# The order of score, maximum and value matmuls in the first attention of a two-attention kernel

## Chip, cores and metric

The kernel runs on one core of one Trainium2 chip. The metric is the device time of one launch in microseconds (us); lower is better. TensorE (PE) multiplies, VectorE (DVE), ScalarE (ACT) and GpSimd (POOL) work beside it, and SyncE (SP) issues transfers. Each engine runs its own program in order, and the programs wait for each other through semaphores.

## What is computed

A block with a modulated layer norm ahead of each half: an attention with 16 query heads of 64 on one shared key and value head over 1024 tokens of two sequences, then a second half with a causal attention of its own and a mixture of eight experts. The change touches the first attention alone:

```python
h = _layernorm(x, axis=-1) * (1 + ca) + sa
q = (h @ Wq + bq).reshape(B, S, H, DK)      # H, DK = 16, 64
k = h @ Wk + bk                             # one head for all
v = h @ Wv + bv
scores = jnp.einsum('bshd,btd->bhst', q, k) / np.sqrt(DK)
w = jax.nn.softmax(scores, axis=-1)
out = jnp.einsum('bhst,btd->bshd', w, v).reshape(B, S, H * DV)
x = x + ga * (out @ Wo + bo)
```

All is float32.

## The kernel before, in words

The first attention is cut into 32 units: two sequences, two halves of 512 queries, eight pairs of heads. The loop over units is at line 1571, with `U` the unit. Keys come in eight tiles of 128. For each unit PE does this work:

- `scores` (line 1374) for a key tile: keys on the partitions of the result, both heads' 512 queries along it, in four terms (high and low parts, and the row maximum taken off), written to one of two places of SC in turn. It waits until ACT has read the tile two before.
- ACT's `exps` (line 560) turns a tile of SC into weights in P. P has four buffers, tile kt uses kt mod 4. So the exp of tile kt waits until `weigh` has read tile kt - 4, and until POOL has added that tile to its sum.
- `weigh` (line 1395): the weighed sums of a key tile, values times weights, added up over eight tiles in PV. `weigh(U, kt)` waits for the exp of its tile. Its matmuls are 128 rows deep and 64 columns wide, in two halves side by side; those of scores and maxima are 64 rows deep and 128 wide.
- POOL adds the eight tiles of P into TS (lines 451 and 454); `denominators(U - 1)` (line 1407) sums them over the partitions into XP. ACT's `inverse` (line 578) takes the logarithm and an exponential of it, DVE's `newton_begin`, `newton_end` and `normalize` (lines 925 to 941) finish the quotient.
- `max_step(U + 2, i)` (line 1352), eight a unit: raw scores of a query tile against half the keys, for the row maxima of the unit after the next. All eight write MX, both banks of it, and step i waits until DVE has reduced step i - 1 (`max_of`, line 905). `max_turn` (line 1370) turns the joined maxima of the next unit into a row, and SP copies that row to where `scores` reads it.
- `q_proj(U + 3)` (line 1345): queries of a later unit; it waits for `normalize(U - 1)`.

The order is written out by hand. A unit has four turns of m; each does: `max_step` 2m, two `scores`, `max_step` 2m + 1, then two `weigh`. The scores run one pair of tiles ahead of the weighed sums, so turn m weighs the tiles 2m and 2m + 1 while it computes scores of 2m + 2 and 2m + 3, and in turn 3 those of the next unit's first two tiles. `max_turn` stands in turn 0 and `denominators` in turn 1, both ahead of `weigh`; `q_proj` in turn 3 ahead of the scores. In the units 30 and 31 there are no max steps; `ahead` puts there pieces of the second attention's maxima instead, in two banks of MX in turn.

DVE's order in a unit (line 1041): `max_of` k for k = 0 to 7, with `newton_begin` ahead of k = 4, `newton_end` behind it, `normalize` behind k = 5. ACT's (line 639): exps 2 and 3, exps 4 and 5, `inverse(U - 1)`, exps 6 and 7, the high part of the projected queries, exps 0 and 1 of the next unit, and a copy of PV.

```python
1363 pe.wait_ge(s["mred"], n - (2 if n < 2 * MAXES else 0))      # max_step: the one place is free
563  act.wait_ge(s["pv"], U * STEPS + kt - 3)                    # exps, kt >= 4
648  exps(U, 4)
649  exps(U, 5)
650  if U:
651      inverse(U - 1)
```

Of the kernel before, what the change touches and what calls it, by code (L numbers as in the profile page):

```python
# [122 lines left out]
def lead(U, m, at):  # L123

    if U not in LEADS:
        return []
    every = [((V, i, j), n) for V in LEADS for i, some in enumerate(LEADS[V]) for j, n in enumerate(some)]
    first = sum(n for place, n in every if place < (U, m, at))
    return pieces(0, first, first + LEADS[U][m][at])
# [24 lines left out]
def build(nc, a_x, Wq, bq, Wk, bk, Wv, bv, Wo, bo, ln1, ln2, wqkv, wo, gate, w13, w2, cin, wmod, rope, out):  # L154
    with ExitStack() as ctx:
# [143 lines left out]
        def buf1(kt):  # L299
            i = kt % 4  # L300
            return P[:, i // 2, 2 * (i % 2):2 * (i % 2) + 2, :].rearrange("p h q -> p (h q)")
# [935 lines left out]
        def _(pe):  # L1237
# [45 lines left out]
            def qkv(n):  # L1283
                pe.wait_ge(s["h3c"], n // 2 + 1)
                for i in range(2):
                    t = 2 * (n % 2) + i
                    ins = mm(bank(("qkv", n, 0))[:, i * QKV:(i + 1) * QKV], HT2[:, t * 128:(t + 1) * 128], WQKVT[:, 0:QKV], start=True, stop=True)
                ins.then_inc(s["qkv"], 1)

            def front(U):  # L1290
                kind, n = FRONT.get(U, (None, 0))
                if kind is None:
                    return
                pe.wait_ge(s["qlo"], min(U + 3, UNITS))
                if U + 2 > last:
                    pe.wait_ge(s["norm"], U - 1)
                if kind == "norm1":
                    pe.wait_ge(s["xn"], 3 + n)
                    turn_rows(XP, XN[:, n, :, :]).then_inc(s["hT"], 1)
                if kind == "keys":  # L1300
                    keys(1, n, XP[:, :])
                if kind == "values":
                    values(1, XP)
                if kind == "out_a":
                    out_part(n, 0)
                if kind == "out_b":
                    out_part(n, 4)
                if kind == "turn":
                    turn_out_part(n)
                if kind == "norm3":  # L1310
                    turn_norm3(n)
                if kind == "qkv":
                    qkv(n)
                if kind == "qa":
                    turn_q(0, n, XP[:, :])
                if kind == "kt":
                    pe.wait_ge(s["ks"], 1)
                    turn_keys(0, n, XP[:, :])
# [26 lines left out]
            def q_proj(U):  # L1345
                b, c, p = part_of(U)
                if p == 0:
                    pe.wait_ge(s["hTc"], 2 * b + c + 1)
                mm(q_place(U), wqs[:, p * 128:(p + 1) * 128], HQ[b][:, c * CH:(c + 1) * CH], start=True,  # L1349
                   stop=True).then_inc(s["q"], 1)  # L1350

            def max_step(T, i):

                t, kc = i // 2, i % 2
                b = T // PER
                o = place(T, i)
                if i == 0:
                    pe.wait_ge(s["qhi"], T + 1)
                    if T % PER == 0:
                        pe.wait_ge(s["kk"], 2 * b + 2)  # L1360
                n = T * MAXES + i
                if n >= 3:
                    pe.wait_ge(s["mred"], n - (2 if n < 2 * MAXES else 0))
                for h in range(2):
                    own = slice(64 * h, 64 * h + 64)
                    ins = mm(o[:, h, :], QH[T % QBUFS][own, t * 128:(t + 1) * 128], KK[b][own, kc * CH:(kc + 1) * CH],  # L1366
                             start=True, stop=True)
                ins.then_inc(s["mx"], 1)
# [26 lines left out]
            def weigh(U, kt):  # L1395
                b = U // PER
                pe.wait_ge(s["exp"], U * STEPS + kt + 1)
                if kt == 0 and U:
                    pe.wait_ge(s["pve"], U)
                if kt == 0 and U % PER == 0:  # L1400
                    pe.wait_ge(s["v1"], b + 1)
                for h in range(2):
                    ins = mm(PV[64 * h:64 * h + 64, :], V1[b][:, kt, :], buf1(kt)[:, h * CH:(h + 1) * CH],  # L1403
                             start=(kt == 0), stop=(kt == NT - 1))
                ins.then_inc(s["pv"], 1)
# [56 lines left out]
            def claim(use):  # L1462

                i = WHERE[use]
                if isinstance(held[i], tuple):
                    taken(*held[i])
                elif held[i] is not None:
                    pe.wait_ge(s["m2red"], held[i] + 1)
                held[i] = use

            def max_pieces(some):
                for n, t, g, groups, masked, k0, w in some:
                    J, i = n // ITEMS, n % ITEMS
                    if i in (0, EARLY):
                        c = 1 if i else 0
                        pe.wait_ge(s["qta"], 2 * J + c + 1)
                        if J % HPG == 0:
                            pe.wait_ge(s["kTa"], 2 * (J // HPG) + c + 1)
                            pe.wait_ge(s["kTd"], 2 * (J // HPG) + c + 1)
                    claim(n)  # L1480
                    o = bank(n)[:, 0:groups * w].rearrange("p (g q) -> p g q", g=groups)
                    for k in range(groups):
                        ins = mm(o[:, k, :], QTA[:, t * 128:(t + 1) * 128], KT[J // HPG][g + k][:, k0:k0 + w],  # L1483
                                 start=k == 0, stop=groups == 1)
                    if groups > 1:
                        ins = mm(o[:, :, w - 128:w], identR[:, :], bc(tri[:, CH - 128:CH], groups), start=False, stop=True)
                    ins.then_inc(s["m2"], 1)
# [47 lines left out]
            def ahead(U, m, at):  # L1535

                max_pieces(lead(U, m, at))
                for event in LEAD_TURNS.get((U, m, at), []):
                    claim(event)
                    beside(*event)  # L1540
# [30 lines left out]
            for U in range(UNITS):  # L1571
                for m in range(STEPS // 2):
                    if m == 0:
                        front(U)
                    if m == 1 and U in (16, 24):
                        pe.wait_ge(s["mrow"], U + 2)
                        qkv(U // 4 - 3)
                    if U + 2 <= last:
                        max_step(U + 2, 2 * m)
                    if U == 30 and m == 0:  # L1580
                        pe.wait_ge(s["mred"], UNITS * MAXES)
                        pe.wait_ge(s["tri"], 1)
                    ahead(U, m, 0)
                    if m == 3 and U + 3 <= last:
                        if U > 0:
                            pe.wait_ge(s["norm"], U)
                        else:
                            pe.wait_ge(s["mrow"], 2)
                        q_proj(U + 3)
                    if m < 3:  # L1590
                        scores(U, 2 * m + 2)
                        scores(U, 2 * m + 3)
                    elif U < last:
                        scores(U + 1, 0)
                        scores(U + 1, 1)
                    if U + 2 <= last:
                        max_step(U + 2, 2 * m + 1)
                    ahead(U, m, 1)
                    if m == 0 and 0 < U < last:
                        pe.wait_ge(s["qlo"], min(U + 3, UNITS))  # L1600
                        if U + 2 > last:
                            pe.wait_ge(s["norm"], U - 1)
                        front_read(U)
                        max_turn(U + 1)
                    if m == 1 and U > 0:
                        if U < last:
                            pe.wait_ge(s["mrow"], U + 2)
                        else:
                            pe.wait_ge(s["h3c"], 3)
                        if U in (16, 24):  # L1610
                            pe.wait_ge(s["rope"], U // 4 - 2)
                        denominators(U - 1)
                    weigh(U, 2 * m)
                    ahead(U, m, 2)
                    weigh(U, 2 * m + 1)
            def weigh2(J, pvi):
                b, c = J // HPG, pvi // 4 and 1
                kt = pvi - 4 * c
# [13 lines left out]
            for J in range(HEADS):  # L1632
                b = J // HPG
                for step in range(FSTEPS):
                    c, kt = step // 4 and 1, step if step < 4 else step - 4
# [127 lines left out]
```

## Time and profile before

| | us |
|---|---|
| median of 3 runs | 1214.33 |
| lowest and highest run | 1213.19 and 1214.53 |
| the profiled execution, its own time | 1215.38 |
| its span, first to last instruction | 1213.6 |

| engine | busy us | share of the span |
|---|---|---|
| PE, matmuls | 1153.2 | 95% |
| PE, weight loads (beside the matmuls) | 661.3 | 54% |
| DVE | 778.2 | 64% |
| POOL | 624.0 | 51% |
| ACT | 602.3 | 50% |

The times of single instructions below come from the profiled execution. A share of busy time is a mean over stages with different limits: the first attention takes the stretch from about 45 to 740 us, the second attention and the experts the rest. The chain of waits is followed back from the last instruction, at each step to what released it. A piece of it runs from the end of the piece before to its own end.

### The profile page before, as it was taken

What the parts mean: (1) busy time and instruction counts of PE and PEld (TensorE: products, weight loads), DVE (VectorE), ACT (ScalarE), POOL (GpSimd) and SP (SyncE); (2) the same over time, 40 slices, a digit from 0 to 9 for tenths busy, and PEclk for the clock granted to TensorE, in tenths of its full rate; (3) what the DMA queues carried; (4) which work ended last, traced back from release to release, by engine and by line L of the source; (5) the groups of instructions that cost most, each with busy time, mean ns of one, the idle gap of its engine ahead of it and who ended that gap; (6) DMA issues with size and microseconds to landing.
All of it is one profiled execution on the core that took longest, in us unless ns stands there. A gap on an engine that the chain in (4) does not pass through costs nothing.

```text
span 1213.6 us, 18340 instructions
## 1 busy us (share of the span) xinstructions
PE 1153.2 (95%) x6824; PEld 661.3 (54%) x6824; DVE 778.2 (64%) x1388; ACT 602.3 (50%) x874; POOL 624.0 (51%) x458
## 2 busy tenths in 40 slices
PE   5899999999999999999999998999999998999997
PEld 3444544445444444444444444566656654688886
DVE  6666666566656657656577746687777674366655
ACT  2255555445654445654455543475666656443221
POOL 1388887777988768988688854132221112100000
PEclk8699999999999999999999999999999999999999
DMA  6000000000000000000000000000000000000000
GB/s 198 1 1 1 1 1 1 1 1 1 2 1 1 1 1 1 1 1 1 1 2 1 2 1 1 1 1 2 1 1 1 2 1 1 1 1 1 18 1 18
DMA packets 9336, 8.36 MB, mean 7 GB/s; under 512 B 3104, under 2 KB 8736, under 8 KB 8992
## 3 DMA queue, kind: packets, MB, share of 16 engines
q1 hardware_dynamic: 9248, 7.19, 1.9%
q8 instruction: 55, 0.90, 0.3%
q14 instruction: 33, 0.27, 0.1%
HBM read 6.01 MB, written 1.05 MB: 6 GB/s over the span
## 4 chain that ended last, share of the span: by engine, by line
PE 86%; DVE 6%; issue 4%; ACT 3%; POOL 1%; DMA 0%; SPq 0%; ACTq 0%; DVEq 0%
PE SC L1392 19%; PE PV L1403 19%; PE MX L1366 6%; PE PV L1628 6%; PE SC L1647 5%; PE MX L1702 5%; PE MX L1483 4%; PE XP L1349 3%; PE XP L1410 2%; PE XP L1272 2%; PE SC L1690 2%; PE SC L1692 2%; DVE MC L909 2%; PE SC L1691 2%; PE MX L1416 1%
## 5 line engine op out<-in xcount | busy, mean ns | idle before, releaser
L454 POOL TENSOR_TENSOR TS<-TS,P 128x1024 f32<-128x1024 f32 x192 | 456.9, 2380 | 97.4 <-ACT P L568 77.1
L909 DVE TENSOR_REDUCE MC<-MX 128x2 f32<-128x1024 f32 x246 | 301.3, 1225 | 163.4 <-PE MX L1366 159.8
L568 ACT ACTIVATE P<-SC 128x1024 f32<-128x1024 f32 x256 | 249.1, 1023 | 213.2 <-PE SC L1392 208.7
L1403 PE MATMUL PV<-P,V 128*64 128x512 f32 x1024 | 248.5, 604 | 0.0
L1392 PE MATMUL SC<-QHL,KK 64*128 64x512 f32 x1024 | 165.9, 402 | 0.0
L1403 PEld LDWEIGHTS PV<-P,V 128*64 128x64 f32 x1024 | 64.4, 136 | 116.1 <-issue 91.4
L465 POOL TENSOR_SCALAR_AFFINE_SELECT P<-P 128x256 f32<-128x256 f32 x64 | 26.2, 409 | 187.9 <-ACT P L732 187.8
L1366 PE MATMUL MX<-KK,QHL 64*128 64x512 f32 x492 | 112.9, 454 | 7.3 <-DVE MC L909 6.3
L1392 PEld LDWEIGHTS SC<-QHL,KK 64*128 64x128 f32 x1024 | 94.6, 187 | 39.4 <-issue 23.9
L732 ACT ACTIVATE P<-SC 128x1024 f32<-128x1024 f32 (+1 forms) x96 | 88.2, 952 | 54.9 <-PE SC L1647 54.7
L451 POOL TENSOR_TENSOR TS<-P 128x1024 f32<-128x1024 f32 x32 | 75.7, 2366 | 70.7 <-ACT P L568 70.7
L988 DVE TENSOR_REDUCE M<-MX 128x1 f32<-128x512 f32 (+2 forms) x127 | 83.3, 684 | 38.8 <-PE MX L1483 21.5
L1366 PEld LDWEIGHTS MX<-KK,QHL 64*128 64x128 f32 x492 | 46.8, 186 | 105.8 <-DVE MC L909 60.6
L1392 PE MATMUL SC<-QHL,KL 64*128 64x512 f32 x512 | 101.8, 393 | 0.0
L1392 PE MATMUL SC<-MWB,OM 64*128 64x512 f32 x512 | 101.5, 392 | 0.0
L771 ACT ACTIVATE P<-SC 128x512 f32<-128x512 f32 x64 | 38.3, 598 | 108.2 <-PE SC L1692 108.1
L732 ACT ACTIVATE AT<-SC 128x512 f32<-128x512 f32 (+2 forms) x96 | 60.7, 670 | 44.4 <-PE SC L1647 43.4
L791 DVE TENSOR_TENSOR P<-P,SC 128x512 f32<-128x512 f32 x64 | 43.9, 687 | 57.8 <-ACT P L771 57.7
L1702 PEld LDWEIGHTS MX<-W2T,P 128*128 128x128 f32 x512 | 60.2, 191 | 12.9 <-DVE P L791 12.2
L1702 PE MATMUL MX<-W2T,P 128*128 128x128 f32 x512 | 64.8, 280 | 2.0 <-DVE P L791 1.4
L576 ACT ACTIVATE QHL<-XP,bqs 128x512 fp32r<-128x512 f32 x31 | 21.3, 688 | 86.5 <-PE XP L1349 86.5
L984 DVE CUSTOM_DVE_ANT_0 TS<-MX,tri 128x384 f32<-128x384 f32 (+1 forms) x75 | 45.2, 619 | 20.3 <-PE MX L1483 19.9
(286 smaller groups left out, 1725.3 us busy)
## 6 DMA issues: line engine op xcount, KB each, us to landing
W13T<-in_L_ffn_w SPq DMA_DIRECT2D x1, 2048.0 KB, 8.0
X<-in_L_attn_x SPq DMA_DIRECT2D x2, 512.0 KB, 5.7
W2T<-in_L_ffn_w SPq DMA_DIRECT2D x1, 1024.0 KB, 9.9
MWB<-MR SPq DMA_DIRECT2D x64, 2.0 KB
out<-AT SPq DMA_DIRECT2D x4, 256.0 KB, 2.3
wqs<-in_L_attn_Wq SPq DMA_DIRECT2D x1, 512.0 KB, 4.0
wos<-in_L_attn_Wo SPq DMA_DIRECT2D x1, 512.0 KB, 5.6
AT<-in_L_wmod SPq DMA_DIRECT2D x1, 384.0 KB, 4.4
```

The source lines that it names most:

```text
L451: pool.tensor_tensor(TS[:, U % 2, :], buf1(0), buf1(1), ALU.add).then_inc(s["sum"], 1)
L454: pool.tensor_tensor(TS[:, U % 2, :], TS[:, U % 2, :], buf1(kt), ALU.add).then_inc(s["sum"], 1)
L568: act.activation(buf1(kt), SCW[:, kt % 2, :], ACT.Exp, scale=DK ** -0.5).then_inc(s["exp"], 1)
L732: act.activation(weights_of(J, step)[:, 2 * hh:2 * hh + 2, off:CH], SC[:, n % 2, :, off:CH], ACT.Exp, scale=HD ** -0.5).then_inc(s["exp2"], 1)
L909: dve.tensor_reduce(MC[:, i % 2, :, i // 2], place(T, i), AX_X, ALU.max).then_inc(s["mred"], 1)
L988: ins = dve.tensor_reduce(M2[:, t, g:g + groups, k], src.rearrange("p (g q) -> p g q", g=groups), AX_X, ALU.max)
L1366: ins = mm(o[:, h, :], QH[T % QBUFS][own, t * 128:(t + 1) * 128], KK[b][own, kc * CH:(kc + 1) * CH], start=True, stop=True)
L1392: ins = mm(SC[:, kt % 2, h, :], k, q[own, :], start=(term == 0), stop=(term == 3))
L1403: ins = mm(PV[64 * h:64 * h + 64, :], V1[b][:, kt, :], buf1(kt)[:, h * CH:(h + 1) * CH], start=(kt == 0), stop=(kt == NT - 1))
L1628: ins = mm(PV[32 * g:32 * g + 32, off:CH], V2[b][:, kt, g, :], weights_of(J, pvi)[:, g, off:CH], start=(kt == 0), stop=(kt == 4 * c + 3))
L1647: ins = mm(SC[:, n % 2, g % 2, off:CH], KT[b][g][:, kt * 128:(kt + 1) * 128], QTB[J % 2][:, c * CH + off:(c + 1) * CH], start=True, stop=True)
L1702: ins = mm(MX[:, c, t * 128:(t + 1) * 128], G[:, c, f, t * 128:(t + 1) * 128], W2T[:, e, f * D:(f + 1) * D], start=(f == 0), stop=(f == 1))
```

## The change

The weighed sums leave the turns 0 and 2. In the turns 1 and 3 those of four tiles stand together. The scores remain two tiles at a time in each turn, and everything else keeps its place in PE's program. The programs of the other engines are the same.

```diff
@@ -1610,9 +1610,13 @@
                         if U in (16, 24):
                             pe.wait_ge(s["rope"], U // 4 - 2)
                         denominators(U - 1)
-                    weigh(U, 2 * m)
-                    ahead(U, m, 2)
-                    weigh(U, 2 * m + 1)
+                    if m % 2:
+                        for kt in range(2 * m - 2, 2 * m + 2):
+                            weigh(U, kt)
+                            if kt == 2 * m:
+                                ahead(U, m, 2)
+                    else:
+                        ahead(U, m, 2)
```

In the listings that follow MX is the place of the max steps, XP under L1372 the turn, XP under L1410 the denominators, XP under L1349 the q projection, SC the scores and PV the weighed sums; x2 and the like count equal instructions in a row, two for a max step, two for a tile of PV.

PE's program at the end of turn 0 and the start of turn 1 of an ordinary unit, before:

```order
L1366 MATMUL MX<-KK,QHL 128x512 x2
L1372 MATMUL XP<-ident,MB 8x128
L1403 MATMUL PV<-P,V 64x512 x4
L1366 MATMUL MX<-KK,QHL 128x512 x2
L1392 MATMUL SC<-QHL,KK 128x512 x4
```

The same place now:

```order
L1366 MATMUL MX<-KK,QHL 128x512 x2
L1372 MATMUL XP<-ident,MB 8x128
L1366 MATMUL MX<-KK,QHL 128x512 x2
L1392 MATMUL SC<-QHL,KK 128x512 x4
L1392 MATMUL SC<-QHL,KL 128x512 x2
```

Between the max steps 1 and 2 the turn alone is left.

PE's program around the denominators of turn 1, before:

```order
L1366 MATMUL MX<-KK,QHL 128x512 x2
L1410 MATMUL XP<-TS,ones 64x512 x2
L1403 MATMUL PV<-P,V 64x512 x4
L1366 MATMUL MX<-KK,QHL 128x512 x2
L1392 MATMUL SC<-QHL,KK 128x512 x4
```

The same place now:

```order
L1366 MATMUL MX<-KK,QHL 128x512 x2
L1410 MATMUL XP<-TS,ones 64x512 x2
L1403 MATMUL PV<-P,V 64x512 x8
L1366 MATMUL MX<-KK,QHL 128x512 x2
L1392 MATMUL SC<-QHL,KK 128x512 x4
```

Four tiles of PV follow the denominators where two did.

PE's program at the end of turn 2 and the start of turn 3, before:

```order
L1392 MATMUL SC<-MWB,OM 128x512 x2
L1366 MATMUL MX<-KK,QHL 128x512 x2
L1403 MATMUL PV<-P,V 64x512 x4
L1366 MATMUL MX<-KK,QHL 128x512 x2
L1349 MATMUL XP<-HQ,wqs 128x512
```

The same place now:

```order
L1392 MATMUL SC<-QHL,KK 128x512 x4
L1392 MATMUL SC<-QHL,KL 128x512 x2
L1392 MATMUL SC<-MWB,OM 128x512 x2
L1366 MATMUL MX<-KK,QHL 128x512 x4
L1349 MATMUL XP<-HQ,wqs 128x512
```

The max steps 5 and 6 stand next to each other, printed as one row of four.

## Rows read from the trace of the kernel before

**Rows 1.** The page: busy time by engine, and the chain's shares.

```profile
PE 1153.2 (95%) x6824; PEld 661.3 (54%) x6824; DVE 778.2 (64%) x1388; ACT 602.3 (50%) x874; POOL 624.0 (51%) x458
...
PE 86%; DVE 6%; issue 4%; ACT 3%; POOL 1%; DMA 0%; SPq 0%; ACTq 0%; DVEq 0%
```

**Rows 2.** Chain of waits, unit 12: start, us, engine and line.

```profile
302.60 0.24 PE MX L1366 x2
302.84 0.20 PE XP L1372
303.04 1.87 PE PV L1403 x8
304.91 0.43 PE MX L1366 x2
...
307.42 1.01 PE XP L1410 x4
308.43 1.72 PE PV L1403 x8
310.15 0.43 PE MX L1366
...
312.41 0.23 PE MX L1366 x2
312.63 1.87 PE PV L1403 x8
314.50 0.43 PE MX L1366 x2
...
324.73 0.43 PE MX L1366 x2
```

**Rows 3.** Timeline of DVE, unit 12: start, us, instruction, idle time before it.

```profile
309.77 0.70 DVE L791 TENSOR_TENSOR XP<-XP,RD 128x512 f32<-128x512 f32 x1 [1.08 <-ACT RD L584]
310.62 1.23 DVE L909 TENSOR_REDUCE MC<-MX 128x2 f32<-128x1024 f32 x1
311.76 0.69 DVE L932 SCALAR_TENSOR_TENSOR XP<-XP,RD 128x512 f32<-128x512 f32 x1
312.68 1.23 DVE L909 TENSOR_REDUCE MC<-MX 128x2 f32<-128x1024 f32 x1 [0.23 <-PE MX L1366]
313.82 0.68 DVE L941 SCALAR_TENSOR_TENSOR AT<-OE,XP 128x512 f32<-128x512 f32 x1
```

**Rows 4.** Timeline of ACT, unit 12: two exps, then the inverse of the denominators.

```profile
306.30 1.95 ACT L568 ACTIVATE P<-SC 128x1024 f32<-128x1024 f32 x2 [2.30 <-PE SC L1392]
308.48 0.60 ACT L582 ACTIVATE RD<-XP 128x512 f32<-128x512 f32 x1 [0.23 <-PE XP L1410]
309.11 0.63 ACT L584 ACTIVATE RD<-RD 128x512 f32<-128x512 f32 x1
```

**Rows 5.** Chain of waits, unit 28, where a max step waited.

```profile
655.82 1.22 DVE MC L909
657.04 0.04 issue
657.08 0.50 PE MX L1366 x2
```

**Rows 6.** The page's groups: reduces of the second attention's maxima.

```profile
L988 DVE TENSOR_REDUCE M<-MX 128x1 f32<-128x512 f32 (+2 forms) x127 | 83.3, 684 | 38.8 <-PE MX L1483 21.5
```

**Rows 7.** Stretches: us, busy us of PE, PEld, DVE, ACT, POOL; PEclk; DMA.

```profile
711.90:713.90 2.00, 0.05 (x3) 0.06 (x2) 0.00 (x0) 1.76 (x5) 0.42 (x1) 1.00 0.00 0
...
715.50:718.90 3.40, 3.40 (x17) 2.41 (x15) 0.55 (x1) 1.49 (x2) 1.07 (x1) 0.50 0.00 0
...
531.00:533.00 2.00, 0.05 (x1) 0.08 (x2) 0.00 (x0) 1.76 (x5) 1.40 (x1) 1.00 0.00 0
533.00:537.00 4.00, 4.00 (x29) 2.56 (x31) 2.11 (x2) 2.63 (x3) 0.92 (x1) 1.00 0.00 0
```

## Prediction

> **What bounds the kernel now.** I read the page first. TensorE (PE) is busy for 95% of the span and owns 86% of the chain that ended last [rows 1]; its instructions in program order set the time, and other engines matter where PE waits for them. The change sits in the first attention, so next I read the chain of waits over one ordinary unit (unit 12) [rows 2]. From the max step at 304.91 to the same one at 324.73 it takes 19.82 us, and the chain there names nothing but PE: this stage has no wait to spare and none to remove. The reader is to see two prices there. The weighed sums (PV) of two tiles take 1.87 us after a max step but 1.72 us after the denominators, which have the same shape: 0.15 us is the price of going over to that shape. A max step takes 0.43 us after PV but 0.24 and 0.23 us after scores: 0.20 us is the price of going back. So one pair of tiles fewer to change over for is worth 0.35 us.
>
> Then I read the timeline of VectorE (DVE) and ScalarE (ACT) in the same unit [rows 3, 4]. All eight max steps of a unit write one place in PSUM, and each waits until DVE has reduced the one before it: 1.23 us, begun 0.04 us after the max step ended (310.15 + 0.43 = 310.58, reduce at 310.62). The wait never shows, because scores or PV always stand between two max steps. That cover is what the change moves.
>
> **The change part by part.** No instruction is added or removed; PE's order alone changes. I call max steps 0 to 7 by their number in a unit, and count each from its end.
>
> *Between max 1 and max 2.* Now the turn (0.20), PV of two tiles (1.87) and max 2 (0.43) follow: max 2 ends 2.50 us after max 1 [rows 2]. With PV gone only the turn is left to cover the reduce. The reduce ends at 0.04 + 1.23 = 1.27 us. Unit 28 shows a max step that really waited for DVE: released 0.04 us after the reduce, it took 0.50 us [rows 5]. So max 2 ends at 1.81 us: **-0.69**. PE stands idle for 1.11 us of it.
>
> *From the denominators to max 6.* I count from the end of the denominators (308.43). Now PV, max 4, scores, max 5, PV and max 6 follow and max 6 ends at 314.50 + 0.43, which is 6.50 us later [rows 2]. After the change four tiles of PV stand first, 0.86 each, 3.44 in all. Two waits come of it.
>
> ACT's exps of tiles 4 and 5 need the buffers that PV of tiles 0 and 1 read. These were free long before; now the first comes free at 0.86, and the two exps (1.95 us, [rows 4]) run from 0.90 to 2.85. ACT's program has the logarithm and exponential of the previous unit's denominators behind these exps; they take 1.26 us (308.48 to 309.74) and end at 4.14 instead of 1.31. DVE's first Newton step waits for that and stands ahead of the reduce of max 4 on DVE's queue. It runs from 4.17 to 4.87 (0.70, [rows 3]), the reduce of max 4 to 6.10.
>
> PE has ended max 4 at 3.44 + 0.43 = 3.87 and the scores at 5.70 (1.83 lies between 310.58 and 312.41). Max 5 can start only at 6.14, waits 0.44, and ends at 6.64. DVE does its second Newton step next, from 6.01 (1.14 after the reduce began, as 310.62 to 311.76) to 6.70, then the reduce of max 5 until 7.93. Nothing stands between max 5 and max 6 any more: max 6 starts at 7.97 and ends at 8.47. Against 6.50 that is **+1.97**, of which 1.72 is moved-in PV, less the moved-out PV, and the rest is waiting.
>
> *Behind max 6.* The q projection also waits for DVE's normalize, 1.14 behind the beginning of the last reduce and 0.68 long [rows 3]: 6.70 + 1.14 + 0.68 = 8.52. It starts at 8.56 where max 6 has ended at 8.47: **+0.1**.
>
> *The last group.* Behind max 7 stand four tiles instead of two: **+1.72**. ACT's first two exps of the next unit now wait for the first of them. They end about 0.86 + 0.15 + 1.95 = 2.96 us after the group began, plus two latencies of 0.04. PE has 1.87 + 1.72 = 3.59 us of PV and a max step before it asks for them; this edit is hidden, and if it were not, up to some tenths of a microsecond a unit would be lost.
>
> POOL's adds follow the exps, but there is cover: it is busy 624.0 us in the whole span against PE's 1153.2 [rows 1], and the unit becomes longer. SyncE's transfers of the row of maxima are issued in the same place. I cost both at nothing.
>
> **Sum.** -0.69 + 1.97 + 0.1 + 1.72 = 3.1 us a unit. Units 1 to 27: 27 x 3.1 = 83.7. Units 28 and 29 already wait for DVE in this place (unit 28: max 5 starts at 657.08, right behind a reduce, [rows 5]); I allow 2.2 each, 4.4, with 1.5 and 3.1 as ends. Unit 0 has no denominators and no turn: max 2 then moves by 1.81 - (1.87 + 0.43) = -0.49, max 5 waits for nothing and max 6 starts 0.04 + 1.23 + 0.04 behind it, ending 1.81 after max 5 instead of 2.30; with 2 x 1.72 that is +2.5. Units 30 and 31 have no max steps but the masked pieces of the second attention in two banks: five of these now stand in a row twice a unit. A reduce of one takes 0.68 [rows 6], so two or three of them may show, less the saved changes of shape; I take 3 for both units together, with -2 and +7 as ends. In all 83.7 + 4.4 + 2.5 + 3 = 93.6, say 94 us. The profiled execution took 1215.38 us for a span of 1213.6; it is 1.05 above the median of the runs, so against the median the forecast is 1214.3 + 94 = **1308 us**.
>
> **Rivals.**
> (a) *The clock gives way.* In each unit PE would now idle 0.44 + 1.33 + 0.09 us within 3 us around max 5 and 6. Two rows show idle PE of about that size: after 2.00 us with 0.05 busy from 711.90 the granted clock stood at 0.50 (1.2 GHz) from 715.50 to 718.90; after the like at 531.00 it stayed at 1.00 (2.4 GHz) [rows 7]. So both can happen. One fall takes half of 3.4 us, 1.7; if 10 of 30 units have one, 17 us: 1325 us; if all have, 51: 1359. The Trainium skill, "TensorE: Matmul & The Clock Gate", section "A second HAM failure mode: psum-queue depth-cycling", says that a PE which idles briefly and often between groups of matmuls can swing between its two clock levels. By that rule this change would pay for its waits twice; the trace agrees in the first of the two places and not in the second.
> (b) *Newton isn't held up.* If the logarithm came early as now, the reduce of max 4 would be hidden, max 5 would end at 5.93, its reduce at 7.20 and max 6 at 7.74: 0.73 less a unit, 30 x 0.73 = 22 us less: 1286 us. Against it speaks the order in ACT's program.
> (c) *Faster.* The saved changes of shape, 2 x 0.35 us in each of 32 units, 22 us, show and the waits don't: 1192 us. It is the reduce between max 1 and max 2 that decides, with that between 5 and 6: this needs a max step to be free again within the 0.20 us of the turn, where DVE's reduce alone lasts 1.23. Waits of less than 0.35 each would still make it faster. I see nothing in the rows for it.
> (d) *No change at all* would need PE to have had slack that the waits fill; the chain shows none.
>
> **How the numbers follow.** Forecast 0.64; (a) 0.25; (b) 0.06; (c) 0.03; (d) and the rest 0.02. The range reaches from 1288 (the smaller ends of units 28 to 31 take off 6.4 us, and 0.15 us off each of the three waits of 30 units another 13.5) to 1340, which takes in (a) with up to 19 falls; (b), (c) and the far end of (a) are left out. A difference of under 0.2% (2.4 us) could not be told from none. Faster 0.03, same 0.02, slower 0.95.
>
> **What would show it.** The distance from the max step behind the turn to the same one in the next unit should go from 19.82 to 22.9 us. In the idle times before PE's max steps (and their weight loads), DVE's reduce should come up as the releaser with 1.1, 0.4 and 1.3 us a unit, some 85 us in all. DVE's first Newton step should wait for ACT until 4.2 us after the denominators, and four tiles of PV should take 3.44 us behind these and 3.59 behind max 7. The later stages should last as long as before. Granted clock under 1.00 between 100 and 700 us would mean (a); max 5 starting right behind the scores would mean (b). A unit under 19.8 us would overturn the working as a whole.

## The result, and the profile after

| | us |
|---|---|
| changed kernel, median of 4 runs | 1337.09 (1333.21 to 1345.9) |
| kernel before, median of 4 runs beside them | 1214.43 |
| ratio | 1.1022, 95% interval 1.0981 to 1.1064 |
| the profiled execution and its span | 1345.9, 1344.2 |

The change makes the kernel 10% slower: 123 us by the medians, 130.5 by the two profiled executions. The forecast was 94.

The page of the changed kernel, with its engines, its chain and the group of the max steps:

```profile
PE 1198.4 (89%) x6824; PEld 690.3 (51%) x6824; DVE 769.8 (57%) x1388; ACT 598.2 (44%) x874; POOL 622.4 (46%) x458
...
PE 68%; DVE 14%; ACT 9%; issue 8%; DMA 0%; ACTq 0%; SPq 0%; DVEq 0%
...
L1366 PE MATMUL MX<-KK,QHL 64*128 64x512 f32 x492 | 118.1, 475 | 84.4 <-DVE MC L909 83.4
```

Against [rows 1] PE's share of the chain falls from 86 to 68%, and DVE, ACT and issue take its place (issue is time in which an engine waited for nothing that the profile shows). The last row shows the new wait: PE idles 84.4 us before max steps, 83.4 of them until DVE's reduce has ended.

The chain of waits of the changed kernel over unit 12, the unit of [rows 2]:

```profile
353.91 0.50 PE MX L1366 x2
...
356.47 1.01 PE XP L1410 x4
357.48 0.88 PE PV L1403 x4
...
358.43 0.81 ACT P L568
...
359.35 1.02 ACT P L568
360.37 0.50 ACT RD L582
...
360.89 0.64 ACT RD L584
...
361.56 0.70 DVE XP L791
362.25 1.12 DVE MC L909
363.38 0.60 DVE XP L932
...
365.12 0.69 DVE AT L941
...
365.85 1.13 PE XP L1349 x2
...
369.27 3.58 PE PV L1403 x16
...
376.70 0.49 PE MX L1366 x2
```

One after another: the first tile of PV frees a buffer, ACT's two exps use it, ACT's inverse stands behind them, DVE's Newton steps wait for the inverse, the reduces stand behind the Newton steps, and the q projection waits for normalize. The unit takes 376.70 - 353.91 = 22.79 us, where it took 19.82. The timeline of PE shows the idle times in the same unit, in brackets:

```profile
353.91 0.50 PE L1366 MATMUL MX<-KK,QHL 64*128 64x512 f32 x2 [1.12 <-DVE MC L909]
...
363.43 0.50 PE L1366 MATMUL MX<-KK,QHL 64*128 64x512 f32 x2 [0.25 <-DVE MC L909]
365.26 0.50 PE L1366 MATMUL MX<-KK,QHL 64*128 64x512 f32 x2 [1.32 <-DVE MC L909]
```

These are max 2, max 5 and max 6. The waits account for some 3 us a unit, about 90 us in all; the rest of the 130.5 us is the clock, as the following rows show. Stretches of the changed kernel (columns as in [rows 7]):

```profile
312.90:316.30 3.40, 1.74 (x11) 0.64 (x9) 3.39 (x5) 1.73 (x2) 3.26 (x2) 1.00 0.00 0
316.30:319.70 3.40, 3.40 (x10) 1.60 (x12) 1.78 (x2) 0.69 (x1) 3.26 (x2) 0.50 0.00 0
319.70:411.80 92.10, 80.97 (x491) 41.54 (x488) 51.71 (x66) 43.06 (x63) 67.46 (x42) 1.00 0.00 1
```

In the first PE was busy for 1.74 of 3.40 us; it holds the waits of a unit's max 5 and 6. In the next the granted clock is 0.50, 1.2 GHz. Then it stays at 1.00, 2.4 GHz, for 92 us with the same waits in each of its units. So the same waits let the clock fall in some units and not in others. The chain of waits shows what a fall costs, in the unit with it and in the next one:

```profile
316.23 2.04 PE XP L1349 x2
318.27 2.73 PE SC L1392 x14
...
341.16 1.12 PE XP L1349 x2
342.29 2.05 PE SC L1392 x16
```

(2.04 - 1.12) + (2.73 - 2.05) = 1.6 us. Over the span the mean granted clock is 0.948, where it was 0.980:

```profile
core 0: 1344.2 us, clock 0.948
```

That makes 2 x 0.052 x 1344.2 = 140 us at the lower level against 2 x 0.020 x 1213.6 = 49, so 91 us more; half of it, 46, would be lost if PE always had work, and it waits for part of it.

The trace also separates waits and clock unit by unit, by the time from the start of one unit's denominators to the next one's, in the units 1 to 25. Where the clock stays up, this time is 2.9 to 3.2 us longer than in the kernel before. Where 3.4 us at 1.2 GHz fall into it, it is 4.4 to 4.9 us longer; where two such stretches do, 6.1. So one fall costs some 1.6 us. There are 20 of them in these units, and none in the kernel before. The stretch behind the last denominators takes as long as before, 463.5 us against 463.8.

### The profile page after: what moved, and what is told of

Read it like the earlier page. It is cut to its first block, busy times and chain, and to the rows that moved or that the text cites. A ratio compares the mean times of both kernels' runs of the same rounds, so it can differ in the third digit from the quotient of the medians.

```text
span 1344.2 us, 18340 instructions
## 1 busy us (share of the span) xinstructions
PE 1198.4 (89%) x6824; PEld 690.3 (51%) x6824; DVE 769.8 (57%) x1388; ACT 598.2 (44%) x874; POOL 622.4 (46%) x458
## 4 chain that ended last, share of the span: by engine, by line
PE 68%; DVE 14%; ACT 9%; issue 8%; DMA 0%; ACTq 0%; SPq 0%; DVEq 0%
PE SC L1392 16%; PE PV L1403 11%; DVE MC L909 7%; PE PV L1632 5%; PE SC L1651 5%; PE MX L1706 4%; PE MX L1366 4%; ACT P L568 4%; PE XP L1349 3%; PE MX L1483 3%; PE XP L1272 2%; PE SC L1694 2%; PE SC L1696 2%; PE SC L1695 2%; PE XP L1410 2%
## 5 line engine op out<-in xcount | busy, mean ns | idle before, releaser
L1403 PE MATMUL PV<-P,V 128*64 128x512 f32 x1024 | 234.6, 599 | 0.0
L1366 PE MATMUL MX<-KK,QHL 64*128 64x512 f32 x492 | 118.1, 475 | 84.4 <-DVE MC L909 83.4
L1392 PE MATMUL SC<-QHL,KK 64*128 64x512 f32 x1024 | 182.6, 437 | 0.0
L1403 PEld LDWEIGHTS PV<-P,V 128*64 128x64 f32 x1024 | 70.7, 138 | 140.7 <-issue 124.0
L1392 PEld LDWEIGHTS SC<-QHL,KK 64*128 64x128 f32 x1024 | 104.1, 206 | 50.8 <-issue 33.4
L1392 PE MATMUL SC<-QHL,KL 64*128 64x512 f32 x512 | 108.8, 420 | 0.0
L1392 PE MATMUL SC<-MWB,OM 64*128 64x512 f32 x512 | 107.4, 414 | 0.0
L791 DVE TENSOR_TENSOR XP<-XP,RD 128x512 f32<-128x512 f32 x32 | 22.4, 700 | 107.8 <-ACT RD L584 107.8
```

The source lines that it names most:

```text
L1392: ins = mm(SC[:, kt % 2, h, :], k, q[own, :], start=(term == 0), stop=(term == 3))
```

## Experiments

Theory: PE waits for DVE's reduces where their cover went, and the idle PE lets the clock fall on top. The ratios are to the kernel before, on the same chip.

**The inverse first.** ACT's `inverse` changes places with two exps:

```diff
-                exps(U, 4)
-                exps(U, 5)
                 if U:
                     inverse(U - 1)
+                exps(U, 4)
+                exps(U, 5)
```

> The changed kernel, with ACT's inverse of the denominators put ahead of the exps of tiles 4 and 5. Theory (PE waits for DVE's reduces, and the idle PE costs clock): DVE's first Newton step is no longer held up, max 5 starts right behind the scores, a plain unit goes from 22.8 to about 22.1 us, 21 us in all; with 1.3 instead of 1.8 us of idle PE in a row most falls of the clock go too, worth some 20 us or more: 1280 to 1300 us. Rival (the 30 us beyond the forecast are longer waits in single units, not the clock): only the 21 us, 1316 us, and the granted clock of the stage as low as in the changed kernel.

Measured: 1297.16 us, ratio 1.0677 (1.0659 to 1.0695). The chain of waits:

```profile
343.31 0.43 PE MX L1366 x2
343.75 1.86 PE SC L1392 x16
345.61 0.26 PE MX L1366 x2
...
365.61 0.43 PE MX L1366
```

Max 5 stands right behind the scores, and the unit takes 365.61 - 343.31 = 22.30 us, 0.5 less than 22.79. That is 15 us for 30 units of the 40 gained; the other 25 go with the clock, which stands at 0.975 over the span instead of 0.948. In the units 1 to 25 of the profiled execution six falls are left of 20. The rival, 1316 us, is out.

**A filler where PE idles.** To the changed kernel, between max 5 and 6, with `zeros` a tile of zeros:

```diff
                     else:
                         ahead(U, m, 2)
+                        if m == 2 and U + 2 <= last:
+                            for h in range(2):
+                                mm(PV[64 * h:64 * h + 64, :], zeros[:, :],
+                                   W2T[:, 0:2, :].rearrange("p e d -> p (e d)"), start=False, stop=False)
```

> The changed kernel, with two matmuls of a zero value tile added to PV between the max steps 5 and 6, in units 0 to 29; they add nothing to the sums and last 0.86 + 0.15 us, less than the 1.33 us in which PE stands idle there. Theory: no wait becomes shorter, a plain unit stays at 22.8 us, but the granted clock stays at 1.00 in nearly all of the first attention: about 1305 us, 1298 to 1315. Rival (the clock falls for another reason, or the excess over the forecast isn't the clock): 1330 us or more.

Measured: 1307.87 us, ratio 1.0764 (1.0737 to 1.0792). PE in the timeline:

```profile
349.37 0.50 PE L1368 MATMUL MX<-KK,QHL 64*128 64x512 f32 x2 [0.25 <-DVE MC L911]
349.80 1.08 PE L1625 MATMUL PV<-W2T,zeros 128*64 128x512 f32 x4
351.19 0.50 PE L1368 MATMUL MX<-KK,QHL 64*128 64x512 f32 x2 [0.31 <-DVE MC L911]
```

Of the 1.32 us of idle time 0.31 is left; the max step itself starts no earlier (1.82 us behind the start of max 5, 1.83 without the filler), and where the clock stays up a unit is 2.9 to 3.3 us longer than before the change, as without the filler. Yet the kernel with more work is 29 us faster: in the units 1 to 25 the clock falls twice, not 20 times. Mean granted clock from 60 to 680 us, last but two in the row, in the changed kernel:

```profile
60.00:680.00 620.00, 545.97 (x3005) 274.64 (x3002) 324.85 (x399) 266.68 (x352) 420.71 (x212) 0.95 0.00 1
```

and with the filler:

```profile
60.00:680.00 620.00, 569.32 (x3237) 277.03 (x3234) 337.74 (x413) 277.79 (x365) 438.13 (x219) 0.99 0.00 1
```

**The filler elsewhere**, inside the last group of sums, ahead of `weigh(U, 7)`, where PE doesn't idle:

```diff
                         for kt in range(2 * m - 2, 2 * m + 2):
+                            if kt == 7 and U + 2 <= last:
+                                ...
                             weigh(U, kt)
```

> The changed kernel with the same two added matmuls as in the run with filler, but inside the last group of four sums, where PE never idles. Theory (it is the idle PE between max 5 and 6 that lets the clock fall): 0.86 us more a unit and the falls stay: 1337 + 26 = 1363 us, 1350 to 1375. Rival (more matmuls in a unit keep the clock up wherever they stand): at or below 1335 us.

Measured: 1350.19 us, ratio 1.1133 (1.1109 to 1.1157), 13 us more than the changed kernel where 26 were added. The clock stands between the two:

```profile
60.00:680.00 620.00, 545.92 (x3062) 268.69 (x3060) 321.99 (x396) 264.09 (x349) 417.55 (x210) 0.97 0.00 1
```

The same two matmuls make 42 us of difference by their place. Of these, 26 are their own time, which the idle time had hidden; the other 16 go with the clock, which falls ten times in the units 1 to 25 where it fell twice with the filler in the idle time. So the place counts. But falls became fewer than the 20 of the changed kernel here too, which the theory didn't foresee; whether the longer unit or the added work did it stays open.

**One group at a time.** Four sums together in turn 1 only:

```diff
-                    if m % 2:
-                        for kt in range(2 * m - 2, 2 * m + 2):
+                    if m != 0:
+                        for kt in range(2 * m - 2 * (m == 1), 2 * m + 2):
```

> Four sums together in turn 1 only, the tiles 4 and 5 in turn 2 and 6 and 7 in turn 3 as before the change. Theory: the wait between max 1 and 2 and the late Newton step stay, nothing else: -0.69 + 1.72 + 0.72 = 1.75 us a unit, about 52 us in all, 1266 us, clock at 1.00 in most of the stage since the idle times of 1.1 and 0.4 us lie far apart. Rival (any idle time of 1.1 us lets the clock fall): 1290 us or more.

Measured: 1263.33 us, ratio 1.0407 (1.0390 to 1.0425). In turn 3 only (`m != 2`, and `m == 3` for `m == 1`):

> Four sums together in turn 3 only, the tiles 0 and 1 in turn 0 and 2 and 3 in turn 1 as before the change. Theory: only max 6 waits for the reduce of max 5, and the q projection for normalize: -0.49 + 0.09 + 1.72 = 1.3 us a unit, about 40 us in all, 1254 us. The surplus of this run and of the one with the first group alone should add up to that of both without the clock's part, about 92 us. Rival (the idle 1.3 us alone let the clock fall): 1280 us or more.

Measured: 1265.97 us, ratio 1.0426 (1.0408 to 1.0443). By the chain of waits a plain unit takes 21.36 us with the first group (max step at 340.22 to max step at 361.58) and 21.24 with the second (342.54 to 363.78), 1.54 and 1.42 more than 19.82; together 2.96, and both groups together cost 2.97. The waits add up. The second run is 12 us over its forecast. Its granted clock from 60 to 680 us is 0.99 and the first one's 1.00, and in the units 1 to 25 it falls four times, in the first run never. So with idle times of 1.3 us the clock fell now and then, with those of 1.1 us it did not.

**Six of eight maxima left out**, so that no reduce is waited for. These kernels don't compute the right sums and serve for their time alone. First in pairs, then in fours (the part of the edit in `max_step`):

```diff
+                if T >= 2:
+                    if i not in (0, 3):
+                        return
```

> The order of the kernel before with only the max steps 0 and 3 of each unit from unit 2 on (six of eight maxima are left out, and the exps get a smaller scale so that they stay finite), ACT's inverse ahead of the exps 4 and 5. Control for the next run. Theory: six max steps of 0.23 us fewer a unit, 30 x 1.4 = 41 us less than the kernel before, about 1173 us.

> The same with the changed order: four sums together twice a unit, the max steps 0 and 3 alone, which have four scores between them, so no reduce is waited for. Theory: the saved changes of shape show by themselves: against the run in pairs 0.15 us for the first and 0.15 to 0.35 for the second pair, so 0.3 to 0.5 us a unit, 10 to 16 us in 32 units. Rival (standing together saves nothing, or PE's changes of shape are hidden): no difference beyond 0.2%.

Measured: 1187.16 us (ratio 0.9768, 0.9756 to 0.9781) and 1165.68 (0.9619, 0.9591 to 0.9646): 21.5 us between them, more than expected. But the pairs, themselves 14 us over their forecast, had a wait of their own, in the chain:

```profile
332.61 0.88 PE PV L1409 x4
...
333.82 1.01 ACT P L568
...
334.88 2.14 PE SC L1398 x16
```

Two tiles of PV end 1.72 us after 332.61, at 334.33, and the scores start at 334.88: they wait for the exp that stands behind the inverse. So the pairs were run again with the inverse in its old place, beside the fours:

> The run with few maxima and sums in pairs again, with ACT's inverse behind the exps 4 and 5 as in the kernel before (six of eight maxima left out from unit 2 on, smaller scale of the exps). In the first such run PE's scores of tile 6 waited 0.55 us a unit for the exp of tile 4, which stood behind the inverse. Theory: this wait goes, 0.55 us in 30 units, from 1187 to about 1171 us; against the run with fours the gain of standing together is then 5 to 8 us, not 21. Rival (the 21 us were all saved changes of shape): 1185 us or more.

> The same kernel as the run with few maxima and fours, once more beside the last one on the same chip: 1165 us.

Measured: pairs 1161.10 us (0.9582, 0.9563 to 0.9602), fours 1165.01 (0.9594, 0.9581 to 0.9607). The gain is gone. The pairs are 26 us below the earlier run in pairs and 10 below their forecast; the wait of 0.55 us in 30 units is 16 of the 26, and what the other 10 were stays open. The chain of waits shows a plain unit in pairs:

```profile
73.78 1.72 PE PV L1409 x8
...
92.03 1.72 PE PV L1409 x8
```

and in fours:

```profile
73.45 3.43 PE PV L1409 x16
...
91.44 3.43 PE PV L1409 x16
```

18.25 against 17.99 us: standing together is worth 0.26 us in this unit (0.2 in most others), and by the medians even that is lost elsewhere. The traces show where: up to the denominators of unit 28 the fours gain 3 us, and from there to the last ones, where the pieces of the second attention's maxima stand, they lose 11. There the chain goes over DVE's reduces of several pieces in a row, as in the fours at 653.25, and the clock is at its lower level for 13.6 us instead of 6.8; how the 11 divide stays open.

```profile
653.25 1.38 DVE M L990 x2
```

**Covering the reduces.** With one group of four and the max steps moved (`max_step` numbers 0, 3 and 6 at the head of the turns 0, 2 and 3; 1, 2, 4 and 7 behind the scores; 5 and the q projection at the end of turn 2):

> Built on the kernel before: four sums together in turn 1, the others in pairs, and the max steps placed anew so that each pair of neighbours has work between: max 2 behind scores 4 and 5, max 3 behind the four sums, max 4 behind scores 6 and 7, max 5 behind the sums 4 and 5, then the q projection, then max 6. ACT's inverse stands ahead of the exps 4 and 5, DVE's Newton steps and normalize ahead of the reduce of max 3. Theory: no max step waits for a reduce, and one change of shape a pair is saved: 0.15 + 0.20, less 0.19 where scores now follow the turn, 0.16 us a unit, about 5 us against the next run, 1208 us or a little less. Rival (waits come back in another place, since a reduce or a Newton step is late): 1220 us or more.

Measured: 1235.38 us, ratio 1.0167 (1.0153 to 1.0181): the rival's side. The chain:

```profile
75.13 3.43 PE PV L1401 x16
...
82.96 0.45 PE MX L1364 x2
...
83.43 1.24 DVE MC L909
...
84.71 0.49 PE MX L1364 x2
...
95.10 3.44 PE PV L1401 x16
```

The unit takes 19.97 us, 0.15 more than before: the q projection (1.06 us) doesn't cover the reduce (1.24). But this and the like in the units 1 to 27 is only some 8 of the 21 us. Another 8 are lost in one place, behind the denominators of unit 29:

```profile
692.94 0.80 PE L1364 MATMUL MX<-KK,QHL 64*128 64x512 f32 x2 [3.29 <-DVE MC L909]
```

Here the reduce that max 5 waits for stands behind DVE's copies of queries for the second attention (686.89 to 691.67 in its timeline). PE idles 3.29 us, and the granted clock is 0.50 from 692.8 to 699.4. So the order opened two waits, not one. The control in pairs:

> The same order of max steps, inverse, Newton steps and q projection, with all sums in pairs as in the kernel before: the control for the run with one group. Theory: PE has as much work as before and waits only less in units 28 and 29: 1212 to 1214 us. Rival (the new order itself costs or saves something): outside 1208 to 1218 us.

Measured: 1262.94 us, ratio 1.0383 (1.0358 to 1.0408), so no control: with only two tiles of PV behind the denominators, the reduce of max 3 comes too late behind all three Newton steps (it ends 4.62 us after the denominators, at 349.73 in the chain, and max 4 starts at 349.77). Then two groups of four, with the max steps between matmuls of the scores:

```diff
+                max_step(T, 0)
+                scores(U, 2)
+                scores(U, 3, (0, 1))
+                max_step(T, 1)
+                ...
+                scores(U, 3, (2, 3))
+                scores(U, 4, (0, 1))
+                max_step(T, 2)
```

> Units 0 to 29 with four sums together twice, as in the change, and the max steps set among the scores, whose shape they share: max 1 after six pairs of score matmuls, max 2 after the turn and four, max 3 after six, max 4 behind the first four sums, max 5 after two tiles of scores, max 6 after the q projection and two pairs, max 7 after six. ACT's inverse stands ahead of the exps 4 and 5, DVE's Newton steps and normalize behind the reduce of max 3. Units 30 and 31 as in the kernel before. Theory: each pair of neighbours has at least 1.31 us of work between, so nothing waits for a reduce, the clock stays up, and the saved changes of shape are left: 0.35 for the second group and about 0.16 for the first, where the scores now follow the turn: 0.5 us a unit, a plain unit at 19.3 us, 1199 us, 1194 to 1206. Rival (PE waits again in a place that the order opens, as in the run with one group): 1214 us or more.

Measured: 1235.15 us, ratio 1.0157 (1.0140 to 1.0174). The chain has no engine but PE in it, and still:

```profile
75.31 3.43 PE PV L1408 x16
...
81.01 0.23 PE MX L1370 x2
...
89.02 1.41 PE SC L1396 x12
90.42 0.43 PE MX L1370 x2
...
95.50 3.43 PE PV L1408 x16
```

The unit takes 20.19 us. A max step after 1.84 us of scores takes 0.23, one after 1.4 us takes 0.43: the reduce ends just in time to start it, and too late for its weight load to be ahead. In the timeline the weight load of the step at 90.42 waits for the reduce:

```profile
90.35 0.19 PEld L1370 LDWEIGHTS MX<-KK,QHL 64*128 64x128 f32 x2 [0.36 <-DVE MC L909]
```

Four of the eight max steps of this unit pay these 0.2 us, which is 0.8 of the 0.9 us by which the unit is over the expected 19.3. The units 1 to 27 make some 10 of the 21 us; the rest is lost behind them, and by what stays open. No version that computes all maxima beat the kernel before.

## Why the prediction came out as it did

The direction, the place and the waits were as forecast; the case taken as likeliest was not the one that came. It held the clock at 1.00. The runs show that rival (a) happened: 1337 us lies between its 1325 and 1359. That 1337 lies in the stated range, 3 us below its upper end of 1340, owes something to luck: the range took in up to 19 falls of the clock, and the profiled execution, at 1345.9, lies outside it.

- *Between max 1 and 2*: 1.12 us of idle PE against 1.11. Right.
- *The late inverse*: DVE's first Newton step starts at 361.56, 4.08 us after the denominators (4.17 forecast); max 5 waits 0.25 (0.44), max 6 1.32 (1.33). With the inverse first the unit became 0.5 us shorter, where rival (b) put 0.73.
- *A plain unit*: 22.79 us against 22.9. The sum was 0.1 us a unit too high; 2.97 where it put 3.1.
- *The units 28 to 31*: put at 7.4 us together. With the filler, where the clock falls once more than before in this stretch, the time from the denominators of unit 28 to the last ones is 11.9 us longer than in the kernel before, so this term was 2 to 3 us too small, about as much as the units before were put too high.
- *The clock*: the step that failed. The prediction drew on two rows with 2 us of idle PE, one with a fall and one without [rows 7], and gave falls 0.25, ten of them for the price of 17 us. The profiled execution had 91 us more at the lower clock, which is some 27 stretches of 3.4; the other three runs, with granted clocks of 0.955 to 0.960, had 17 to 21 by the same sum. Each cost some 1.6 us. The filler took 29 us back and left the waits: 1307.87 us, near the 1308 that the forecast without the clock had said. The Trainium skill, "TensorE: Matmul & The Clock Gate", section "A second HAM failure mode: psum-queue depth-cycling", says that a PE which idles often and briefly between groups of matmuls swings between its two clock levels. This trace agrees, with 0.948 over the span, though in 7 of the units 1 to 25 the clock did not fall.
- *The saved changes of shape*: put at 0.35 for each group, 0.7 a unit, in rival (c). Where hardly anything else waits, the two groups together save 0.26 in a unit. The rival (c) had no ground.

## What to carry to other kernels

Work between two uses of one buffer is cover, even where it looks like a costly change of shape: count what each use needs until it is free again before taking the cover away. Here a max step could start 1.31 us after the one before it, but it took 0.43 us behind 1.4 us of other work and 0.23 behind 1.72 us or more. A wait of the engine that sets the time may be paid twice, once more through its clock; a cheap test is a matmul of zeros in the idle time. When a wait moves one engine, follow the queues behind it: here a later buffer moved ACT, then DVE, then PE.

## What had not been expected of the hardware

Added matmuls made a kernel faster by 29 us (1337.09 to 1307.87) where they filled idle time of PE, through the granted clock (0.95 to 0.99 from 60 to 680 us). With the same waits in each unit, the clock fell in some and stayed at 1.00 for 92 us in others. And a matmul pair released just in time took 0.43 us, where one released earlier took 0.23.
